# Late keys of the second layer scored for the late queries alone, two heads on two column tiles

### What does this kernel compute?

```python
x  = L0_attn_X                                      # (1, 1024, 256)
xn = _layernorm(x)
x  = x + _L0_attn_ref(xn, ...) + _L0_ffn_ref(xn, ...)
xn = _layernorm(x)
return x + _L1_attn_ref(xn, ...) + _L1_ffn_ref(xn, ...)

def _L1_attn_ref(x, wq_sem, wk_sem, wq_geo, wk_geo, wv, wo, gate_logit):   # H = 16, DS = DG = 64, DV = 128
    qs, ksem = x @ wq_sem, x @ wk_sem               # heads of 64
    qg, kg   = _rope(x @ wq_geo), _rope(x @ wk_geo) # heads of 64
    scores = g * (qs @ ksem.T) / 8 + (1 - g) * (qg @ kg.T) / 8     # g = sigmoid(gate_logit), by head
    scores = where(causal, scores, -1e9)
    return (softmax(scores) @ (x @ wv)).reshape(b, sl, H * DV) @ wo

# _L1_ffn_ref: router softmax, top 4 of 32 experts (96 wide), and a shared expert (512 wide), silu gated
```

### Which lines change?

Step `S` of a head becomes three steps for a pair of heads. `SC` scores keys 512 to 1023 for queries 64 to 127 alone: two products of 64 output rows, the even head's into rows 0 to 63 and the odd head's into rows 64 to 127 of one bank. `SA`, one per head, scores keys 0 to 511 for all 128 queries. Masking and row extremes are done for each of the three; a new step `SM` takes the lower of the two extremes of the late rows, in four operations on one column; `E` and `EC` are three exponentials; the row sums are added in `WO`. `TB` turns late probabilities once for two heads. The first rotated keys of the second half, `(0, 1)`, and the first group's rotated queries are placed by VectorE in place of transfers. In the list, transfers count as 7.0 and 6.5 us rather than 2.6 and 2.4, weight loads have durations and are waited for, and some orders differ: `Q(0)` comes after `KR(0, 1)`, and the routing is split in two.

```diff
+KEYS_BY_VECTOR, QUERIES_BY_VECTOR = {(0, 1)}, {0}
...
+SCORES = [s for p in range(H1 // 2) for s in (("SC", p), ("SA", 2 * p), ("SA", 2 * p + 1))]
+PAIR_SCORES = 3
...
-    cost = {"KS": 2.6, "KR": 2.6, "Q": 1.75, "R": 0.3, "HT": 0.35, "S": 1.75, "TA": 0.45, "TB": 0.45, "PX": 7.8,
+    cost = {"KS": 2.6, "KR": 2.6, "Q": 1.75, "R": 0.3, "HT": 0.35, "SC": 1.1, "SA": 0.9, "TA": 0.45, "TB": 0.45, "PX": 7.8,
...
-            return [[("dve", s, 2.4, (0, 1)), ("pool", s, 2.6, ()), ("sp", ("MK",) + s[1:], 2.6, ())]]
+            return [[("dve", s, 2.4, (0, 1)), ("pool", s, 2.6, ()), 
+                     (mover(*s[1:]), ("MK",) + s[1:], 3.5 if s[1:] in KEYS_BY_VECTOR else 7.0, ())]]
...
-            free[e] = at + ((0.6 if s[0] in ("MK", "MQ") else 0.1) if e == "sp" else dur)
+            free[e] = at + ((5.2 if s[0] in ("MK", "MQ") else 0.4) if e == "sp" else dur)
...
-    join = [("join", j) for j in range(TPC, NT)] + [("T", 0)]
+    join = [("join", TPC), ("join", TPC + 1), ("T", 0)] + [("join", j) for j in range(TPC + 2, NT)]
     turns = [("T", 1)]
-    first = join + [keys[0][0], keys[0][2], ("Q", 0), keys[0][1], keys[0][3], ("R", 0)]
+    first = join + [keys[0][0], keys[0][2], keys[0][1], ("Q", 0), keys[0][3], ("R", 0)]
...
+                elif name == "EC":
+                    n = step[1]
+                    act.wait_ge(combined, COMBINES * (n + 1))
+                    nc.scalar.activation(probs_C[:, n % NPROBS, :], probs_C[:, n % NPROBS, :], ACT.Exp, scale=-1.0,
+                                         bias=bias_C[:, n:n + 1], accum_out=row_sum_C[:, n:n + 1]).then_inc(exped_C, 1)
...
+                elif name == "MK":
+
+                    _, g, c = step
+                    dve.wait_ge(key_rot, 2 * (g * NC + c + 1))
+                    for half in range(2):
+                        for i in range(HG):
+                            nc.vector.tensor_copy(keys[g % 2][geo_rows(i, half), i, c * CH:(c + 1) * CH],
+                                                  rot[i * HF1:(i + 1) * HF1, c, half, :]).then_inc(geo_out[c], 16)
...
+                    if g in QUERIES_BY_VECTOR:
+                        for i in range(HG):
+                            rows = slice(i * HF1, (i + 1) * HF1)
+                            for half, op in enumerate((ALU.subtract, ALU.add)):
+                                nc.vector.tensor_tensor(q[geo_rows(i, half), g * HG + i, :], q_prod[rows, 2 * half, :],
+                                                        q_prod[rows, 2 * half + 1, :], op).then_inc(q_geo_out[g % 2], 16)
+                        continue
...
+                elif name in ("SC", "SA"):
+
+                    n, u = step[1], SCORES.index(step)
                     dve.wait_ge(l1.mask_in, 16)
-                    dve.wait_ge(scored, h + 1)
-
-                    if h >= NPROBS:
-                        wait_full(dve, ("TB", h - NPROBS))
-                    nc.vector.tensor_tensor_reduce(probs[:, h % NPROBS, :], bank[:, S_BANK:S_BANK + NC, :]
-                                                   .rearrange("p b t -> p (b t)"), mask, -1.0, 3.0e38, ALU.add, ALU.min,
-                                                   neg_max[:, h:h + 1]).then_inc(masked, 1)
+                    dve.wait_ge(scored, u + 1)
+                    if n >= NPROBS:
+                        wait_full(dve, ("TB" if name == "SC" else "TA", n - NPROBS))
+                    tile, low, cols = (probs_C, neg_max_C[:, n, 0:1], slice(CH, T)) if name == "SC" else (
+                        probs, neg_max[:, n:n + 1], slice(0, CH))
+                    nc.vector.tensor_tensor_reduce(tile[:, n % NPROBS, :], bank[:, S_BANK + u % 2, :], mask[:, cols],
+                                                   -1.0, 3.0e38, ALU.add, ALU.min, low).then_inc(masked, 1)
+                elif name == "SM":
+
+                    n = step[1]
+                    done = COMBINES * n
+                    even, odd = neg_max[:, 2 * n:2 * n + 1], neg_max[:, 2 * n + 1:2 * n + 2]
+                    dve.wait_ge(masked, PAIR_SCORES * (n + 1))
+                    nc.vector.tensor_tensor(odd[LATE_ROWS], odd[LATE_ROWS], neg_max_C[LATE_ROWS, n, 0:1], ALU.min
+                                            ).then_inc(combined, 1)
+                    nc.vector.tensor_tensor(even[LATE_ROWS], even[LATE_ROWS], neg_max_C[EARLY_ROWS, n, 0:1], ALU.min
+                                            ).then_inc(combined, 1)
+                    dve.wait_ge(combined, done + 2)
+                    nc.vector.tensor_copy(bias_C[LATE_ROWS, n:n + 1], odd[LATE_ROWS]).then_inc(combined, 1)
+                    nc.vector.tensor_copy(bias_C[EARLY_ROWS, n:n + 1], even[LATE_ROWS]).then_inc(combined, 1)
...
+                    nc.vector.tensor_copy(moved_sum[LATE_ROWS, pairs], row_sum_C[EARLY_ROWS, pairs]
+                                          ).then_inc(sums_joined, 1)
+                    nc.vector.tensor_tensor(odds, odds, row_sum_C[LATE_ROWS, pairs], ALU.add).then_inc(sums_joined, 1)
+                    dve.wait_ge(sums_joined, 3 * g + 2)
+                    nc.vector.tensor_tensor(evens, evens, moved_sum[LATE_ROWS, pairs], ALU.add).then_inc(sums_joined, 1)
...
-                    if h >= 1:
-                        pe.wait_ge(masked, h)
+                    if u >= 2:
+                        pe.wait_ge(masked, u - 1)
                     else:
                         pe.wait_ge(xT_lo_done, NC * KT)
-                    for c in range(NC):
-                        last = nc.tensor.matmul(bank[:, S_BANK + c, :], q[:, h, :],
-                                                keys[g % 2][:, i, c * CH:(c + 1) * CH], start=True, stop=True)
+                    for h in heads:
+                        key = keys[g % 2][:, h % HG, :]
+                        if name == "SA":
+                            last = nc.tensor.matmul(bank[:, S_BANK + u % 2, :], q[:, h, :], key[:, 0:CH],
+                                                    start=True, stop=True)
+                        else:
+                            last = nc.tensor.matmul(bank[LATE_ROWS if h % 2 else EARLY_ROWS, S_BANK + u % 2, :],
+                                                    q[:, h, LATE_ROWS], key[:, CH:T], start=True, stop=True)
                     last.then_inc(scored, 1)
...
+                    src = probs if name == "TA" else probs_C
                     for b in range(HEAD_T):
-                        j = b + (HEAD_T if name == "TB" else 0)
                         last = nc.tensor.transpose(place(step)[:, b * NQ:(b + 1) * NQ],
-                                                   probs[:, h % NPROBS, j * P:(j + 1) * P], ident[:])
+                                                   src[:, n % NPROBS, b * P:(b + 1) * P], ident[:])
...
+    own_mask = np.concatenate([own_mask[:, 0:CH], np.tile(own_mask[NQ // 2:, CH:], (2, 1))], axis=1)
```

More of the change, by code:

```diff
@@ L1163, in layer1_plan, with mover @@
     bank_free = {n: 0.0 for n in range(L1_BANKS)}
+    def mover(g, c):
+        return "dve" if (g, c) in KEYS_BY_VECTOR else "sp"
     def mu(w):
         return 2 * KT * w * 4 / 2400
-    cost = {"KS": 2.6, "KR": 2.6, "Q": 1.75, "R": 0.3, "HT": 0.35, "S": 1.75, "TA": 0.45, "TB": 0.45, "PX": 7.8,
+    cost = {"KS": 2.6, "KR": 2.6, "Q": 1.75, "R": 0.3, "HT": 0.35, "SC": 1.1, "SA": 0.9, "TA": 0.45, "TB": 0.45, "PX": 7.8,
             "WV": 1.75, "WO": 1.75, "join": 0.9, "T": 0.9}
@@ L1177, in pe_needs, with data_needs @@
     def pe_needs(s):
+        n = s[0]
+        if n in RING_NAME and (at := RING_ORDER.index((RING_NAME[n], s[1]))) >= Layer1.NRING:
+            loaded = [("sp", ("load_ring", at - Layer1.NRING))]
+        elif n in ("MU", "DN") and s[1] >= 2:
+            loaded = [("sp", ("load_gu" if n == "MU" else "load_down", s[1] - 2))]
+        else:
+            loaded = []
+        return loaded + data_needs(s)
+    def data_needs(s):
         n = s[0]
@@ L1189, in pe_needs @@
             return [("act", ("HT", s[1]))]
[L1190 to L1193, removed]
+        if n in ("SC", "SA"):
+            g = s[1] // (HG // 2 if n == "SC" else HG)
+            need = [("dve", ("QS", g)) if g in QUERIES_BY_VECTOR else ("sp", ("MQ", g))] + [(mover(g, c), ("MK", g, c)) for c in range(NC)]
             need += [("act", ("KS", g, c)) for c in range(NC)]
-            return need + ([("dve", ("S", h - 1))] if h else [])
+            u = SCORES.index(s)
+            return need + ([("dve", SCORES[u - 2])] if u >= 2 else [])
         if n in ("TA", "TB"):
-            return [("act", ("E", s[1]))]
+            return [("act", ("E" if n == "TA" else "EC", s[1]))]
         if n == "PX":
-            return [(e, (t, s[1] * HG + i)) for i in range(HG) for e, t in (("act", "TA"), ("dve", "TB"))]
+            return [("act", ("TA", s[1] * HG + i)) for i in range(HG)] + [("dve", ("TB", s[1] * 2 + i)) for i in range(2)]
         if n == "WV":
@@ L1211, in follow_needs @@
         if (e, n) == ("act", "KS") and s[1] >= 2:
```

(117 more changed lines are left out.)

9 lines of the change are left out of this document (4 added, 5 removed).

### Where does the old version spend its time?

The page is one execution under the profiler, slowest core; times in us unless marked ns, Lnnn a source line. Parts: engine busy times, 40 slices in busy tenths (PEclk is TensorE's granted clock), DMA queues, the critical chain, the costliest instruction groups (busy, mean ns, idle before and its releaser), DMA issues. The chain is left out here.

```text
span 425.2 us, 6863 instructions; the slowest of 8 cores (419.6 to 425.2 us)
## 1 busy us (share of the span) xinstructions
PE 384.2 (90%) x2646; PEld 265.1 (62%) x2646; DVE 244.2 (57%) x470; ACT 190.3 (45%) x345; POOL 58.4 (14%) x48
## 2 busy tenths in 40 slices
PE   0497989999999999999987839999999999999987
PEld 0386878876545545445476725776777786776664
DVE  3949996689868768740267763545536334233431
ACT  1333660356766777666432712653345254231121
POOL 0334405500000000000020623042013000000000
PEclk9998998999999999999998987999999999999999
DMA  7905735103033212008223353505214135012581
GB/s 199 321 19 150 241 79 154 52 2 77 19 62 74 54 27 76 3 3 253 103 72 136 103 183 99 141 18 141 64 49 119 44 99 186 0 39 74 180 262 54
DMA packets 18008, 42.84 MB, mean 101 GB/s; under 512 B 4636, under 2 KB 7468, under 8 KB 17720
## 3 DMA queue, kind: packets, MB, share of 16 engines
q1 hardware_dynamic: 17976, 42.41, 33.3%
HBM read 33.09 MB, written 4.33 MB: 88 GB/s over the span
## 5 line engine op out<-in xcount | busy, mean ns | idle before, releaser
L876 DVE TENSOR_REDUCE b_maxes<-bank 128x2 f32<-128x1024 f32 (+2 forms) x96 | 87.0, 952 | 21.7 <-PE bank L931 13.9
L847 ACT ACTIVATE work<-bank 128x512 f32<-128x512 f32 x125 | 69.0, 596 | 40.1 <-PE bank L931 30.7
L1033 PE MATMUL bank<-work,v_all 128*32 128x512 f32 (+3 forms) x336 | 40.2, 495 | 0.0
L1757 DVE CUSTOM_DVE_ANT_0 work<-bank,work 128x1024 f32<-128x1024 f32 x16 | 19.5, 1220 | 22.0 <-PE bank L1919 14.6
L1813 POOL TENSOR_TENSOR d_wk_lo<-wk_raw,spare 128x1024 fp32r<-128x1024 f32 x4 | 9.6, 2400 | 160.0 <-DVE acc L268 135.6
L1849 PE MATMUL bank<-xT_hi,spare 128*128 128x512 f32 x64 | 27.2, 425 | 2.5 <-DVE xT_lo L1508 2.5
L1623 ACT COPY heads<-bank 128x512 f32<-128x512 f32 x16 | 9.4, 586 | 41.6 <-PE bank L1928 41.6
L1883 PE MATMUL bank<-work,xqT 128*128 128x384 f32 (+1 forms) x80 | 25.9, 466 | 1.5 <-DVE work L1703 1.5
L1009 PE MATMUL bank<-xT_hi,xT_lo 50*128 50x512 f32 (+3 forms) x120 | 25.6, 426 | 0.2 <-ACT work L847 0.2
L1849 PE MATMUL bank<-xT_hi,d_wk_lo 128*128 128x512 f32 x64 | 25.8, 403 | 0.0
L1849 PE MATMUL bank<-xT_lo,spare 128*128 128x512 f32 x64 | 25.7, 401 | 0.0
(11 more groups left out here) (194 smaller groups left out, 798.1 us busy)
## 6 DMA issues: line engine op xcount, KB each, us to landing
work<-in_gu SPq DMA_DIRECT2D x8, 768.0 KB, 4.4
work<-in_down SPq DMA_DIRECT2D x8, 384.0 KB, 3.2
wk_raw<-in_w_k SPq DMA_DIRECT2D x4, 512.0 KB, 4.4
work<-in_w_q SPq DMA_DIRECT2D x4, 512.0 KB, 9.2
work<-in_w_v SPq DMA_DIRECT2D x4, 512.0 KB, 3.6
v_all<-x SPq DMA_DIRECT2D x32, 64.0 KB, 2.2
work<-x SPq DMA_DIRECT2D x32, 64.0 KB, 2.3
work<-in_w_o SPq DMA_DIRECT2D x4, 512.0 KB, 3.5
```

Of the source, the lines that this page charges most:

```text
L847: nc.scalar.activation(probs(head, n), bank[:, E_BANK + t % 3, :], ACT.Exp, scale=SCALE0).then_inc(exped, 1)
L876: last = nc.vector.tensor_reduce(maxes[:, p % 2, c, :, i], bank[:, first:first + 2, col:col + w], AX_X, ALU.max, negate=True)
L1033: last = nc.tensor.matmul(bank[32 * h:32 * h + 32, values_bank(g, c), first - c * CH:end - c * CH], v_all[:, j, g * GH + h, :], src, start ...
L1757: nc.vector.tensor_tensor_reduce(probs[:, h % NPROBS, :], bank[:, S_BANK:S_BANK + NC, :] .rearrange("p b t -> p (b t)"), mask, -1.0, 3.0e3 ...
```

### How fast was the old version?

| | |
|---|---|
| time, median of 3 runs (lowest, highest) | 426.46 us (426.22, 426.67) |
| profiled execution: time, span of its slowest core | 427.15 us, 425.2 us |
| spans of the eight cores | 419.6 to 425.2 us |
| granted TensorE clock, mean | 0.98 |
| busy: PE, DVE, ACT, POOL | 384.2 (90%), 244.2 (57%), 190.3 (45%), 58.4 us (14%) |
| scores of layer 1 on VectorE (L1757) | x16, 1220 ns each |
| exponentials of layer 1 on ScalarE (L1615) | x16, 1150 ns each |

### What happened to the run time?

Faster: a run takes 2.9% less time than it did.

| | before | after |
|---|---|---|
| time, median (lowest, highest), 6 runs each | 426.36 us (425.91, 446.31) | 413.88 us (412.72, 437.35) |
| ratio of after to before, 95% interval | | 0.9707 (0.9678 to 0.9736) |
| profiled execution: time, span of its slowest core | 427.15, 425.2 us | 415.63, 413.8 us |
| TensorE busy on that core | 384.2 us | 377.9 us |

The change takes 12.5 us off, 2.9%.

A forecast was written before the change was run, and what follows sets the result against it. TensorE was taken to set the time from layer 1's first scores to the expert tail. Scores, transposes, gap and clock gave minus 17 us, 2.5 us was given back: 426.5 - 14.5 = 412 us, range 406 to 419.

The forecast's parts named there:

- TensorE bounds layer 1, and a microsecond less of its work counts: From layer 1's first scores to the expert tail, TensorE has almost no idle time; VectorE and ScalarE have room.
- Scores from 27.5 to 20.6 us: Layer 1 scores of 16 heads: late keys in eight steps of 0.86 us on side-by-side column tiles, minus 6.9 us.
- Transposes, minus 3.5 us: Layer 1 transposes: eight of the 32 blocks of four go, minus 3.5 us.
- The idle time before the first scores 5.5 us shorter: TensorE's idle 3.7 us up to 250 and 6.1 us after, mostly for rotated-key transfers, shrinks by 5.5 us.
- The key copies: Before the first scores: eight VectorE copies, at most 0.69 us each, follow the rotation directly; VectorE is 86% busy.
- The clock behind it, 1.2 us better: Behind the gap before the first scores, 7.9 us at clock 0.77 cost 1.8 us; 1.2 us is regained.
- 2.5 us given back by the longer chain and the expert tail: A pair's longer chain, and less attention work hiding the experts' weight loads and final serial steps, cost 2.5 us.
- The rival that it named: Eight pairs each leave TensorE over 2 us without filler, column tiles serial (6.9 us back): about 429 us; any slowdown over 0.2%: 0.04.

### Why the time fell, and why the prediction was only partly right

**The main cause.** The change brings 12.5 us (426.4 to 413.9 us) by two parts that need each other. Scoring the late keys for the late queries alone, two heads in one step (the pairing), takes about 7.6 us of work off TensorE in layer 1, by the durations in the chain (from 222 us on its busy time fell by 6.9 us on the slowest cores). The list made ahead that orders the steps now counts a group's transfers as 6.5 to 7 us with the queue held for 5.2 us and waits for weight loads, and so puts other work ahead of the steps that need them. With the pairing alone the kernel took 433.0 us against 427.4 us. With all but the pairing it took 419.5 us. With the pairing and nothing but the new counting it took 409.5 us, and with the pairing and the new fixed orders, but the old counting, 433.6 us. So the counting is what turns the pairing from a loss into a gain; that is shown by the last two, which differ from the pairing alone in one part of the list each, the first on two executions.

**How less work made it slower.** The kernel before waited for transfers once, 8.2 us ahead of the first scores, though its list counted a group's eight transfers as 2.6 us. Why the error did not show later is argued and not shown: its scores were longer, and its list left other steps between a transfer and its use. With shorter scores and the same counts the list drew up another order, in which TensorE waited 4.9, 2.7, 3.8 and 4.2 us for transfers and weights, and ran at 0.51 to 0.64 of the clock behind the last three. The eight issues of one group's half of keys, or of its queries, take 4.8 to 6.2 us of the queue, at least 0.6 us each, and the last lands later still: a 64 KB transfer has a median of 2.2 us from issue to landing. The Trainium skill ("DMA: Bandwidth & Descriptors", Anatomy of one DMA) gives a fixed part of about 2.0 us for each transfer on another issuing path. The 2.2 us measured here lie near it, but what the list lacked most were the issues of a group, at 4.9 us over twice as long.

Now the prediction, term by term.

- *TensorE bounds layer 1, and a microsecond less of its work counts.* **This is the step that does not hold by itself.** It held with the new list (the pairing took it from 419.5 to 413.9 us, 5.6 of 7.6 us, or 4.3 by the ratios) and not with the old one (from 427.4 to 433.0 us). The prediction took the order of the work as given, and had no term at all for the counting in the list, which decides it.
- *Scores from 27.5 to 20.6 us.* Mis-sized: the chain gives 8 x 2.93 = 23.4 us, 4.1 us less in place of 6.9. The column tiles overlap as was said (with full-width products one after the other a pair's late step took 1.76 us in place of 1.01, and the kernel 417.8 us), but the step takes 1.01 and not 0.86 us, and the full-array step behind it takes 0.2 us more, with a weight load that comes only with its own product. The overlap was read in layer 0 from the starts alone, and the 0.86 us are those of one full-width product of 512 columns. Why the load comes late no run here shows.
- *Transposes, minus 3.5 us.* Right: 1.31 us a pair in place of 1.74.
- *The idle time before the first scores 5.5 us shorter.* The size is right: on the slowest cores the idle time from 240 us to the first scores, which the prediction read as 3.7 + 6.1 us, fell to 4.2 us, 5.6 us less. But only 4.0 us of it are the wait for rotated keys (8.2 to 4.2 us). The other 1.5 us are a wait for VectorE's products ahead of the first expert step, which the prediction took as part of the gap; it is gone in the kernels with the new fixed orders and there in those without. So the agreement is in part luck. The key copies were priced well (3.57 us for eight, at most 5.5 was allowed), but they queue behind 3.35 us of query placements in the same engine, 0.9 us of them spent beside a GpSimd operation. Moreover the placement is worth nothing of its own: without VectorE's placements the kernel took 412.55 us.
- *The clock behind it, 1.2 us better.* 0.2 us: 7.9 us at 0.77 lost 1.8 us, 3.6 us at 0.56 lose 1.6 us.
- *2.5 us given back by the longer chain and the expert tail.* It did not come. The tail's waits are 2.3 us as before, and in the whole change no pair leaves TensorE waiting for the small operations.
- *Not in the sum:* 0.9 us less waiting for the turned activations, and 1.5 us more for transfers late in layer 1, on the slowest core only.

The forecast, 412 us, was 1.9 us under the 413.9 us measured. That it came so near is in part luck: the shortfalls of scores and clock (2.8 and 1.0 us) met a deduction of 2.5 us that was made for other reasons. The rival that it named, a pair's chain without filler and column tiles one after the other, at 429 us, did not happen; by its own terms it comes to 432 us (426.5 - 17 + 16 + 6.9), not 429. A loss was near all the same, by waits for transfers, which the prediction did not name.

**Still open:** whether the counting of moves or that of weight loads does more (they were changed together), and what the counting brings without the pairing (it was timed only together with the new orders and VectorE's placements, 8 us). Open too is what makes the whole change 4 us slower than the pairing with the counting alone. The 4.2 us before its first scores and the 1.6 us of clock behind them, against 2.5 us more of small waits in the other, would make 3.3 us of it. With transfers in place of VectorE's placements that wait was gone, but up to 5.5 us of others came a little later and the kernel took 412.55 us. Whether the list would lose the wait with queries placed by transfers and keys by VectorE was not tried.

### What carries over to other kernels?

A statically ordered kernel that is full on one engine is only as good as the durations behind its order: before taking work off the full engine, compare every assumed duration with the trace, queue issue time included, since shorter steps can bring it to a transfer before it has landed. When a change has a work part and an order part, time each alone and both together: here +5.6, -8 and -12.5 us. And the earliest start of a stage is not the aim: the fastest kernel here starts its first scores about as late as the kernel before, because other work fills the time.

### What did the runs show of the hardware?

- An idle stretch of TensorE as short as 2.7 us, at a clock of 0.99, was followed by 3.4 us at 0.51, near the lower of the two levels (1.2 and 2.4 GHz). With the lost clock added, the three late waits of the pairing alone cost 4.4, 5.5 and 7.2 us for 2.7, 3.8 and 4.2 us of idle time.
- Two 64-column products with different moving data ran side by side in 1.01 us, against 1.76 us for two of 128 columns. The change back to the full array added 0.2 us.
- VectorE's operations on 32 partitions took 0.28 us for 128 elements with two operands in on-chip memory (seven of eight), and 0.42 us for a copy of 512 elements.
- Beside a GpSimd operation of 2.3 to 2.4 us, such a two-operand operation of VectorE ended only with it: the first query placement took 1.15 us in place of 0.28 us (1.13 to 1.15 us on all eight cores), and with transfers in place of the placements one of 32 columns took 2.25 us in place of 0.19 us.
